# Rows of the maxima turned beside the values, node-wise preparation, and another VectorE order in attention

## The diff under test

In the feed-forward, the two transposes that turn the maxima into rows move from their own place in TensorE's step into the call that computes the values, just ahead of the value matmuls; ScalarE copies the rows after the query copies and just ahead of the value copy, and issues their DMA after that. The set-up of the constant rows clears half of what it cleared, without a wait between, and two of five stacks instead of three before the loop. The preparation's weights lie by node in one array and are loaded node by node with a semaphore each, and the products of a node start when it has landed; the loads of the attention weights move from the preparation to the end of the first feed-forward. In attention, VectorE takes the fourth row maximum after the first rotation, normalizes before the second rotation, and the moments go to the end of the step.

```diff
-def ffn_prepare(k, w, a):
+def ffn_prepare(k, w):
...
         def _(sp):
-            sp.dma_start(k.x[:, :, :], d["x"]).then_inc(x_loaded, 16)
-            for t, n in loads:
-                sp.dma_start(t[tuple([slice(None)] * len(t.shape))], d[n]).then_inc(loaded, 16)
-            sp.dma_start(k.ident[:, :], d["ident"]).then_inc(loaded, 16)
-            for t, n in a.loads:
-                sp.dma_start(t[tuple([slice(None)] * len(t.shape))], d[n]).then_inc(a.loaded, 16)
-            sp.dma_start(a.bo[:, :], d["b_out"].partition_broadcast(P)).then_inc(a.loaded, 16)
+            for c in range(NODES):
+                sp.dma_start(wn[:, c, :, :], d["wn"][:, c, :, :]).then_inc(loaded[c], 16)
+                if c == 0:
+                    sp.dma_start(k.x[:, :, :], d["x"]).then_inc(x_loaded, 16)
+                    sp.dma_start(vec[:, :], d["vec"]).then_inc(vec_loaded, 16)
+                    sp.dma_start(k.ident[:, :], d["ident"]).then_inc(vec_loaded, 16)
+                    sp.dma_start(w.hot[:, :], d["hot"]).then_inc(vec_loaded, 16)
...
-            pe.wait_ge(loaded, 16 * (len(loads) + 1))
             for c in range(NODES):
-                for i, t in enumerate((wq, wk, wv)):
-                    last = nc.tensor.matmul(ps[:, c, i * D:(i + 1) * D], weT[:, i, c, :], t[:, c, :], start=True, stop=True)
+                pe.wait_ge(loaded[c], 16)
+                for i in range(3):
+                    last = nc.tensor.matmul(ps[:, c, i * D:(i + 1) * D], wn[:, c, i, :], wn[:, c, 3 + i, :], start=True, stop=True)
                 last.then_inc(products, 1)
...
+            if following:
+                sp.wait_ge(s["m_in"], 16 * ITEMS)
+                for t, n in following.loads:
+                    sp.dma_start(t[tuple([slice(None)] * len(t.shape))], d[n]).then_inc(following.loaded, 16)
+                sp.dma_start(following.bo[:, :], d["b_out"].partition_broadcast(P)).then_inc(following.loaded, 16)
...
-            def max_rows(m, e, o):
...
             def values(m, e, o):
 
                 if o:
                     pe.wait_ge(s["cf_sb"], o.n + 1)
                 elif e:
                     pe.wait_ge(s["v_sb"], e.n)
+                    if m:
+                        pe.wait_ge(s["mrow_sb"], m.n)
                 if m:
-                    pe.wait_ge(s["mrow_sb"], m.n + 1)
+                    pe.wait_ge(s["mp_sb"], m.n + 1)
+                    for half in range(2):
+                        last = nc.tensor.transpose(mrow_ps[:, half * P:(half + 1) * P],
+                                                   mp[:, half, :, :].rearrange("p t h -> p (t h)"), w.identb[:, :])
+                    last.then_inc(s["m_ps"], 1)
...
                     scores_t(e, 1)
-                if m:
-                    max_rows(m, e, o)
                 if o:
                     context_back(o)
...
                     exponent(e, 0)
-                if m:
-                    act.wait_ge(s["m_ps"], m.n + 1)
-                    if o:
-                        act.wait_ge(s["cb_ps"], o.n + 1)
-                    if m.n >= 2:
-                        act.wait_ge(s["m_in"], 16 * (m.n - 1))
-                    nc.scalar.activation(mrow[:, m.two, :], mrow_ps, ACT.Copy).then_inc(s["mrow_sb"], 1)
...
+                if m:
+                    act.wait_ge(s["m_ps"], m.n + 1)
+                    if e:
+                        act.wait_ge(s["v_ps"], e.n + 1)
+                    if m.n >= 2:
+                        act.wait_ge(s["m_in"], 16 * (m.n - 1))
+                    nc.scalar.activation(mrow[:, m.two, :], mrow_ps, ACT.Copy).then_inc(s["mrow_sb"], 1)
+                if e:
+                    act.wait_ge(s["v_ps"], e.n + 1)
...
+                    nc.scalar.activation(v[:, e.two, :, :, 0:DH],
...
                 if m:
                     act.wait_ge(s["mrow_sb"], m.n + 1)
...
                     nc.scalar.dma_start(stack[ROWS:ROWS + MAXROWS, m.n % STACKS, 0, :, :],
...
-                nc.vector.memset(stack[ROWS:P, p, :, :, :], 0.0).then_inc(s["rows_set"], 1)
-                dve.wait_ge(s["rows_set"], p + 1)
+                nc.vector.memset(stack[ROWS:P, p, 0, :, :], 0.0).then_inc(s["rows_set"], 1)
...
-            for p in range(3):
+            for p in range(2):
                 rows(p)
...
-                if a and a.n + 3 < STACKS:
-                    rows(a.n + 3)
+                if a and a.n + 2 < STACKS:
+                    rows(a.n + 2)
...
                 if m:
                     row_max(m, 0)
+                    row_max(m, 1)
                     negate(m, 0)
-                    row_max(m, 1)
+                    row_max(m, 2)
                 if o:
                     add(o)
-                z = attn_unit(step, PROJ_LAG + 1)
-                if z and z.p == QUADS - 1:
-                    moments(z.b)
-                if m:
-                    negate(m, 1)
                 if f:
                     rotate(f, 0)
                 if m:
+                    row_max(m, 3)
+                    negate(m, 1)
                     invert(m, 0)
+                    normalize(m)
+                    invert(m, 1)
                 if f:
                     rotate(f, 1)
...
-                if m:
-                    invert(m, 1)
-                    normalize(m)
+                z = attn_unit(step, PROJ_LAG + 1)
+                if z and z.p == QUADS - 1:
+                    moments(z.b)
```

More of the change, by code:

```diff
@@ L144, in __init__ @@
         self.hot = k.sb("ffn_hot", [P, HEADS], ctx)
-def ffn_prepare(k, w, a):
+def ffn_prepare(k, w):
     nc, d = k.nc, k.d
     with ExitStack() as ctx:
[L151 to L159, removed]
+        wn = k.sb("prep_wn", [P, NODES, 8, D], ctx)
+        vec = k.sb("prep_vec", [P, 7 * NODES], ctx)
+        be = vec[:, 0:3 * NODES].rearrange("p (a c) -> p a c", a=3)
+        ew = vec[:, 3 * NODES:6 * NODES].rearrange("p (a c) -> p a c", a=3)
+        aw = vec[:, 6 * NODES:7 * NODES]
         ewq = k.sb("prep_ewq", [P, NODES], ctx)
@@ L164, in ffn_prepare @@
         ps = k.psum("prep_ps", [P, 8, 512], ctx)
-        loaded = k.sem("prep_loaded", ctx)
+        loaded = [k.sem(f"prep_loaded{c}", ctx) for c in range(NODES)]
         scaled = k.sem("prep_scaled", ctx)
@@ L173, in ffn_prepare @@
         x_loaded = k.sem("prep_x_loaded", ctx)
+        vec_loaded = k.sem("prep_vec_loaded", ctx)
         stats_sb = k.sem("prep_stats_sb", ctx)
@@ L176, in ffn_prepare @@
         block = ctx.enter_context(nc.Block())
-        loads = [(weT, "weT"), (wq, "wq"), (wk, "wk"), (wv, "wv"), (wo, "wo"), (we, "weq"),
-                 (be, "be"), (ew, "ew"), (aw, "aw"), (w.hot, "hot")]
         @block.sync
         def _(sp):
-            sp.dma_start(k.x[:, :, :], d["x"]).then_inc(x_loaded, 16)
-            for t, n in loads:
-                sp.dma_start(t[tuple([slice(None)] * len(t.shape))], d[n]).then_inc(loaded, 16)
-            sp.dma_start(k.ident[:, :], d["ident"]).then_inc(loaded, 16)
-            for t, n in a.loads:
-                sp.dma_start(t[tuple([slice(None)] * len(t.shape))], d[n]).then_inc(a.loaded, 16)
-            sp.dma_start(a.bo[:, :], d["b_out"].partition_broadcast(P)).then_inc(a.loaded, 16)
+            for c in range(NODES):
[5 more added lines that the diff above has]
+                    sp.dma_start(w.hot[:, :], d["hot"]).then_inc(vec_loaded, 16)
         @block.tensor
         def _(pe):
-            pe.wait_ge(loaded, 16 * (len(loads) + 1))
             for c in range(NODES):
-                for i, t in enumerate((wq, wk, wv)):
-                    last = nc.tensor.matmul(ps[:, c, i * D:(i + 1) * D], weT[:, i, c, :], t[:, c, :], start=True, stop=True)
+                pe.wait_ge(loaded[c], 16)
+                for i in range(3):
+                    last = nc.tensor.matmul(ps[:, c, i * D:(i + 1) * D], wn[:, c, i, :], wn[:, c, 3 + i, :], start=True, stop=True)
                 last.then_inc(products, 1)
-            for c in range(NODES):
-                for i, t in enumerate((wq, wk, wv)):
-                    last = nc.tensor.matmul(ps[:, 6, 4 * c + i:4 * c + i + 1], t[:, c, :], be[:, i, c:c + 1], start=True, stop=True)
+                if c == 0:
+                    pe.wait_ge(vec_loaded, 48)
+                for i in range(3):
+                    last = nc.tensor.matmul(ps[:, 6, 4 * c + i:4 * c + i + 1], wn[:, c, 3 + i, :], be[:, i, c:c + 1], start=True, stop=True)
             last.then_inc(biases, 1)
@@ L202, in _ @@
             for c in range(NODES):
-                last = nc.tensor.matmul(ps[:, 7, c:c + 1], wo[:, c, :], bv[:, c:c + 1], start=True, stop=True)
+                last = nc.tensor.matmul(ps[:, 7, c:c + 1], wn[:, c, 6, :], bv[:, c:c + 1], start=True, stop=True)
             last.then_inc(bvo_ps, 1)
@@ L216, in _ @@
                 nc.vector.bn_aggr(k.mv[:, t, :], stats[:, t, :])
-            dve.wait_ge(loaded, 16 * (len(loads) + 1))
+            dve.wait_ge(vec_loaded, 48)
```

(41 more changed lines are left out.)

## What the kernel has to compute

```python
x = x + 0.5 * ffn(layernorm(x))         # 8 x 256 tokens, 128 wide
x = x + attn(layernorm(x))
x = x + 0.5 * ffn(layernorm(x))

def ffn(inputs):                        # 6 nodes, 8 heads of 16
    nodes = {-1: inputs}
    for c in range(6):
        q = ew[c, 0] * (nodes[in_q] @ We[eq] + be[eq])
        k = ew[c, 1] * (nodes[in_k] @ We[ek] + be[ek])
        v = ew[c, 2] * (nodes[in_v] @ We[ev] + be[ev])
        o = mha(q, k, v, Wq[c], Wk[c], Wv[c], Wo[c])   # softmax over 256 keys
        nodes[c] = act_w[c] * o + q
    return layernorm(nodes[5]) * ln_g + ln_b
# attn: 16 heads of 64, rotary embedding, softmax, output projection
```

## The kernel as it stood

| | |
|---|---|
| median of 3 runs | 2305.01 us (2304.22 to 2311.65) |
| profiled execution, its own time | 2300.82 us |
| its span | 2299.0 us |
| TensorE matmul busy | 2071.4 us, 90% |
| VectorE busy | 1740.1 us, 76% |
| ScalarE busy | 1378.8 us, 60% |
| GpSimd busy | 1001.9 us, 44% |
| granted TensorE clock, mean | 0.959 |

### Profiler output for the unedited kernel

How to read it: one execution, slowest core, us unless ns; L and a number is a source line. 1 busy time by engine, 2 the same in 40 slices (tenths; PEclk the granted TensorE clock), 3 DMA queues, 4 the chain that set the end, 5 groups by cost and what they waited for, 6 DMA issues and landing times. The chain is left out here.

```text
span 2299.0 us, 41230 instructions
## 1 busy us (share of the span) xinstructions
PE 2071.4 (90%) x14740; PEld 1520.2 (66%) x14740; DVE 1740.1 (76%) x3007; ACT 1378.8 (60%) x2687; POOL 1001.9 (44%) x1475
## 2 busy tenths in 40 slices
PE   5899999987999987999999868799999999998978
PEld 4576666755777764767667645577686776775745
DVE  5766666666777758666666755599999999999953
ACT  1666666664777764666666643548558477575422
POOL 2445454524666655454555403043343443333423
PEclk7899999998999997999999989899999999999979
DMA  5555555520000005555555431000000000000000
GB/s 167 140 141 139 136 141 140 142 53 1 2 1 2 1 3 132 138 139 141 142 137 138 112 145 44 0 1 1 1 1 1 1 1 1 1 1 0 1 14 19
DMA packets 147459, 144.78 MB, mean 63 GB/s; under 512 B 14272, under 2 KB 107072, under 8 KB 146368
## 3 DMA queue, kind: packets, MB, share of 16 engines
q1 hardware_dynamic: 127680, 132.78, 21.2%
q10 hardware_dynamic: 19584, 9.44, 2.3%
HBM read 93.94 MB, written 38.80 MB: 58 GB/s over the span
## 5 line engine op out<-in xcount | busy, mean ns | idle before, releaser
L614 DVE TENSOR_REDUCE sb_f_mx<-ps_f_s 128x2 f32<-128x512 f32 x768 | 504.3, 686 | 250.3 <-PE ps_f_s L352 248.7
L538 ACT ACTIVATE sb_f_pt<-ps_f_t 128x1024 f32<-128x1024 f32 x384 | 382.0, 1024 | 62.7 <-PE ps_f_t L369 56.5
L1968 POOL TENSOR_TENSOR sb_mb_h<-sb_mb_h 128x512 f32<-128x512 f32 x128 | 165.9, 1317 | 490.7 <-DVE sb_mb_h L1828 490.7
L352 PE MATMUL ps_f_s<-sb_f_stack 96*128 96x256 bf16 x1536 | 287.9, 280 | 25.9 <-DVE sb_f_mx L614 12.8
L1823 DVE TENSOR_TENSOR_SCAN sb_mb_h<-sb_mb_da,sb_mb_h 128x1024 f32<-128x1024 f32 x128 | 291.1, 2313 | 2.1 <-ACT sb_mb_da L1687 2.1
L1536 PE MATMUL ps_mb_f<-sb_mb_fc,sb_mb_cw 128*128 128x256 f32 x1280 | 285.3, 381 | 2.0 <-ACT sb_mb_fc L1701 2.0
L1536 PEld LDWEIGHTS ps_mb_f<-sb_mb_fc,sb_mb_cw 128*128 128x128 f32 x1280 | 240.4, 190 | 37.0 <-ACT sb_mb_fc L1701 4.3
L1687 ACT ACTIVATE sb_mb_da<-sb_mb_dl,sb_mb_an 128x255 f32<-128x255 f32 x512 | 211.4, 496 | 54.9 <-DVE sb_mb_h L1823 39.4
L369 PE MATMUL ps_f_t<-sb_f_stack 128*128 128x256 bf16 x1536 | 232.6, 274 | 1.4 <-ACT sb_f_pt L538 1.4
L352 PEld LDWEIGHTS ps_f_s<-sb_f_stack 96*128 96x128 bf16 x1536 | 139.7, 99 | 113.3 <-issue 43.5
L433 PE MATMUL ps_f_a<-sb_f_pt,sb_f_v 128*32 128x256 f32 x3072 | 187.0, 384 | 2.0 <-issue 2.0
(11 more groups left out here) (256 smaller groups left out, 4154.9 us busy)
## 6 DMA issues: line engine op xcount, KB each, us to landing
f_scr<-sb_f_parts SPq DMA_DIRECT2D x96, 384.0 KB, 2.7
sb_f_stack<-f_scr SPq DMA_DIRECT2D x192, 192.0 KB, 3.1
sb_f_stack<-f_scr SPq DMA_DIRECT2D x192, 128.0 KB, 3.1
sb_f_stack<-f_scr SPq DMA_DIRECT2D x192, 64.0 KB, 3.4
sb_f_stack<-sb_f_mrow ACTq DMA_DIRECT2D x96, 96.0 KB
sb_mb_cw<-in_cw SPq DMA_DIRECT2D x1, 5120.0 KB, 19.5
sb_m_w<-in_w SPq DMA_DIRECT2D x6, 256.0 KB, 2.8
sb_prep_weT<-in_weT SPq DMA_DIRECT2D x1, 1152.0 KB, 7.3
```

Source lines behind the costliest of these rows:

```text
L352: last = nc.tensor.matmul(s_bank[j % 2][:, h, :], stack[0:ROWS, a.n % STACKS, 0, g * GROUP + pair * 2 + h, half * P:(half + 1) * P], stack ...
L538: nc.scalar.activation(pt[:, e.two, g, half, :, :], t_bank[i % 2][:, :, :], ACT.Exp).then_inc(s["pt_sb"], 1)
L614: nc.vector.tensor_reduce(mx[:, a.two, half, head:head + 2], s_bank[j % 2][:, :, :], AX.X, ALU.max)\
L1968: nc.gpsimd.tensor_tensor(hb[:, c, 0:2, :], hb[:, c, 0:2, :], hb[:, c, 2:4, :], ALU.add).then_inc(s["half_sb"], 1)
```

## Measured

Faster: a run takes 2.4% less time than it did.

The changed kernel takes 2249.35 us (2245.8 to 2256.15, four runs) against 2304.61 us; the ratio is 0.9756, 95% interval 0.9733 to 0.9779, so 55 us or 2.4% faster. The first lines of the page after: span and instructions, then busy time, share and instructions by engine.

A forecast was written before the change was run, and what follows sets the result against it. TensorE was taken to set the feed-forward pace, with a step of 9.27 us. Gains of 40 (transposes), 8 (preparation), 4 (constant rows) and 4 (attention) sum to 56 us: 2305 - 56 = 2249 us, range 2226 to 2278.

The forecast's parts named there:

- 40 us from the new place of the transposes: Feed-forward steps: TensorE no longer waits for GpSimd's split maxima, 0.48 us in about 47 steps of each phase; 40 us booked.
- 8 from the preparation: Preparation: node-wise semaphores start first products at about 4 us, the end comes near 22 us; 8 us off.
- 4 from fewer constant rows: Start of each feed-forward phase: fewer constant rows save 2 us each, 4 us together.
- 4 from attention: Attention: turning the first rotation earlier saves 4 us of about 10; ScalarE's exponentials may take back most of it.
- 45 less 5 for ScalarE: Feed-forward: 45 us saved, 40 booked, as ScalarE's maxima copy and DMA before two exponentials may delay the context copy.
- The strongest way to the other side: Feed-forward: maxima's DMA, issued about 1.5 us later, lands 1 us late in 94 steps; about 2330 us; slower 0.07.
- VectorE would set the pace: Preparation: VectorE's scaling of six nodes, 7.5 us, starts near 12 us; with the biases behind it, the end is near 22.
- a wait of 0.34 us a step for the first rotation: Attention: TensorE waits 0.34 us a step for the first rotation, which the new order turns earlier; 4 us booked.

## Afterwards

### Why the prediction was right

- The forecast was 2249 us, as the sum of four gains: 40 us from the new place of the transposes, 8 from the preparation, 4 from fewer constant rows, 4 from attention. 2249.35 us was measured. The main cause of the outcome is the one that carried the sum: in each feed-forward step TensorE, which sets the pace, stood before the transposes of the row maxima until GpSimd had split the maxima into three bf16 parts, 20.7 us in 39 waits of the first phase's steady part. Moved behind the next score matmuls, they find the parts 1.5 us old. The step fell from 9.27 to 8.72 us. That move alone gave 39.6 us; 40 were booked.
- That the total came out within 1 us is luck: the four runs of the changed kernel lie between 2245.8 and 2256.15 us, and the terms around the main one missed, some high and some low.
- That the wait is what shortens the step, and not the new order on ScalarE that comes with it, was shown with every order left as it was: where GpSimd made one part of three and so was ready in time, the step fell to 8.67 us and the kernel by 51.8 us.
- The 40 us were 45 less 5 for ScalarE, which copies the maxima ahead of two long exponentials. ScalarE cost nothing that TensorE felt: its two exponentials now end at 313.07, and the context copy that TensorE needs follows at 313.04 with no idle time ahead of it, where 0.98 us stood before. The slack is used up; a further move to that place would show. With the transposes moved alone the 82 steady steps of the two phases lost 43.1 us and the kernel 39.6; in that profile the starts of the two phases were 1.7 and 4.0 us longer, which the forecast did not have. So the 40 is right in size, but not for the reason that was given.
- The strongest way to the other side, that the maxima's DMA, issued later, lands late, did not come about in the steady steps: its packets were over near 312.5 us, 1.9 us before the matmuls at 314.45, and TensorE's waits list no DMA there. (Its price, about 2330 us, is some 8 us low by the forecast's own terms: 2305 - 45 - 16 + 94 is 2338.) At the start of the first phase it did come about, in little; TensorE's waits of 30 to 90 us after, where the kernel before has no such line:

```profile
PE ps_f_t L371 <- DMA sb_f_stack<-sb_f_mrow: 1.8, 2, 1.4
```

- The preparation was mis-sized: 8 us were forecast with an end near 22 us; its last step began at 25.95 us, 4.3 us earlier than in the profile before. Six of the eight kernels that were profiled have the old preparation, and there that step began between 27.5 and 30.3 us. The step that failed is that VectorE would set the pace. TensorE did: the timeline after (six matmuls of 128 columns, then six of one column for each node):

```profile
4.36 1.65 PE L190 MATMUL ps_prep_ps<-sb_prep_wn 128*128 128x128 f32 x6 [4.36 <-DMA sb_prep_wn<-in_wn]
7.57 1.44 PE L195 MATMUL ps_prep_ps<-sb_prep_vec,sb_prep_wn 128*128 128x1 f32 x6 [1.55 <-DMA sb_ffn_hot<-in_hot]
9.60 1.65 PE L190 MATMUL ps_prep_ps<-sb_prep_wn 128*128 128x128 f32 x6 [0.60 <-DMA sb_prep_wn<-in_wn]
...
12.18 1.63 PE L190 MATMUL ps_prep_ps<-sb_prep_wn 128*128 128x128 f32 x6
```

  It waits 1.55 us for the small loads and 0.60 us for the second node's weights, and a node then takes it 2.58 us (9.60 to 12.18), against 1.2 us of VectorE's scaling. These matmuls ran at the slower of two paces. In the kernel before, a pair of them took 0.43 us at first and 0.22 us from 20.27; six pairs at 0.22 us would be about 1.3 us a node (an estimate), near VectorE's 1.2. The pace also accounts for the 2.7 us between old preparations: where it held at 0.22 us a pair to the end of the biases, in four profiles, the last step began between 27.5 and 27.8 us; where it fell back to 0.43 us near 23.5, in two, at 30.2 and 30.3. The profile before is one of the two. Against the four, the new preparation is only 1.5 to 1.9 us earlier.
- Fewer constant rows were put at 2 us a phase. Beside the new orders they were worth more, 3.5 us in the first phase and 2.7 in the second by the times to the first context copy. But they were booked as a gain of their own, and that step fails: preparation and rows without the new orders made the kernel 5.9 us slower (ratio 1.0024, interval 1.0009 to 1.0038). TensorE, released earlier by VectorE, only came earlier to the transposes and waited 5.2 us for GpSimd at the start of the first phase instead of 0.7. That accounts for a gain that is missing; in the profile the loss itself lies in matmuls that took longer (busy 2091.4 us, before 2071.4), for a reason that no run shows. Beside the new orders the same part gave about 13.6 us, give or take 6, where 12 were booked. How those 13.6 us divide between preparation, rows and later loads was not run.
- Attention was put at 4 us and gave 6.7 us alone (interval 3.9 to 10.6). The mechanism named was a wait of 0.34 us a step for the first rotation, which the new order turns earlier. That was a wait of TensorE's weight load; its matmul side waited for the rotation only 2.8 us in 230, and taking the wait away shortened an ordinary step by 0.13 us. The sum left out the moments, which stood between TensorE's projection and the rotation in each fourth step: moving only them took 0.6 us from each fourth step and gave 5.7 us alone (interval 2.8 to 9.9). In the first 28 steps they are 3.8 of the 7.6 us that the whole order gave there; the totals can't tell the two apart.
- What stays open: the stretches between the phases came out up to 5 us longer or shorter from kernel to kernel, also where nothing in them was changed (the mixture and state-space part behind the second feed-forward took 953.2 us before, 954.3 after, and 958.2 with the moments alone moved, where TensorE was busy 4.5 us longer with the same matmuls). Sums of parts are good to that much only; 39.6 + 6.7 - 5.9 is 40.4, and the whole gave 55.

### What to carry to other kernels

Look for the place where the engine that sets the pace stands still in every step, and ask what stands ready behind it: work whose input is late by half a microsecond goes later in that engine's order, if its result has slack at the other end. Making the input ready earlier does the same (8.67 us against 8.72). Try the parts of a change in company as well as alone: releasing an engine earlier is worth little as long as it runs into the next wait. And compare a part with several profiles of the old kernel where there are several: the same preparation ended 2.7 us apart in them.

### What the runs showed of the hardware

Small instructions on GpSimd cost far more for each element than larger ones: the five that negate and split 16 maxima of a partition took 0.20 to 0.25 us each and 1.38 us in a row (306.33 to 307.71 before), while the conversion of 512 elements of a partition took 0.61 us. The Trainium skill's GPSIMD Engine Reference, in its section on elementwise work side by side, puts a software dispatch in two hops ahead of each instruction there; the trace agrees in kind, the conversion of 16 elements (0.20 us) taking a third of the time of 512.

The record of the granted clock did not always show TensorE's pace in the preparation. Timeline before:

```profile
19.03 0.64 PE L195 MATMUL ps_prep_ps<-sb_prep_wk,sb_prep_weT 128*128 128x128 f32 x2
19.45 0.64 PE L195 MATMUL ps_prep_ps<-sb_prep_wv,sb_prep_weT 128*128 128x128 f32 x2
...
20.27 0.39 PE L195 MATMUL ps_prep_ps<-sb_prep_wk,sb_prep_weT 128*128 128x128 f32 x2
20.49 0.39 PE L195 MATMUL ps_prep_ps<-sb_prep_wv,sb_prep_weT 128*128 128x128 f32 x2
```

From start to start, two matmuls of 128 columns took 0.43 us from 14.60 to 19.88 and 0.22 us from 20.27, after TensorE had worked from 14.60 without a break; the record reads 1.00 of full clock for both. Near 23.5 us, still without a break, the pace fell back to 0.43 us, and there the record shows it (0.52 for 23.5 to 27.2). After, TensorE ran with two breaks from 4.36, then without one from 9.60 to the end of the biases, and stayed near the slow pace (six in 1.42 us from 12.18, 0.47 a pair). The two paces are a factor of two apart, as the clock's levels of 1.2 and 2.4 GHz are, yet the record reads 1.00 for 0 to 31 us after. The Trainium skill's TensorE: Matmul & The Clock Gate, in the section on seeing it yourself, warns that such records have been found unreliable on this chip; the trace agrees for the stretches that read 1.00 at the slow pace. Start-to-start times of equal matmuls are the safer reading.
